# Products on the two halves of the PE array take turns in the state-space part of an 8-core macaron block

## The chip, the cores and the metric

One Trainium2 chip (trn2), all 8 of its cores. Each core computes one of the 8 sequences, with no exchange between cores. The metric is the device time of one execution in microseconds, that of the slowest of the 8 cores.

## The reference

`x` is 8 sequences of 1024 tokens with 128 channels. Three blocks are added to it in turn: half of a feed-forward block with ternary weights, a state-space mixer with a gated MLP behind it, and the feed-forward block once more. What the change touches lies in the mixer:

```python
def rmsnorm(x, w): return x * rsqrt(mean(x * x, -1) + EPS) * w
# L0_attn, u = layernorm(x), sequence of Lc = 1024 tokens, D = 128 channels
z = rmsnorm(u, pre_norm_w) @ in_proj_w.T
z_pre = causal depthwise convolution of z with short_w (3 taps) + short_b
x2, x1, v = split(z_pre, 3)
h = sum_s(residues[:, s] * exp(log_poles[:, s] * t))        # S = 16 poles a channel
xv = x1 * v
y = (causal long convolution of xv with h + xv * D_skip) * x2
y = y @ out_proj_w.T + u
zm = rmsnorm(y, post_norm_w)
mixer = y + (gelu(zm @ l1_w.T) * (zm @ l2_w.T)) @ l3_w.T
```

## The kernel before

Each core holds its whole sequence in SBUF, as 8 tiles of 128 tokens, and every engine has its program written out by hand in the order in which it runs. Engines meet at semaphores alone. The stages follow each other: feed-forward 1 (to about 29 us of the profiled core), the projections of the mixer (to about 40 us), the state-space part (to about 49 us), output projection and gated MLP (to about 69 us), feed-forward 2.

The long convolution is done in chunks of C = 32 tokens, NC = 32 chunks. The 128 channels lie in 4 quads of 32. `xvT[:, n, :]` holds, for channel n of each quad, the 32 tokens of a chunk on the partitions and the 32 chunks in the columns. PE does three groups of products:

- First group, the state products (line 503): for each channel n of 0 to 31, `v_mat[:, n, :]` (128 rows, 64 columns, float32) times `xvT[:, n, :]` (32 columns) gives what a chunk adds to the states of that channel, 4 quads x 16 states = 64 rows. Channel n is written as n = h * 16 + m. The products with h = 0 go to output partitions 0 to 63, so to the left half of the array's columns, those with h = 1 to partitions 64 to 127. `ps_state[g]` (bank 0 for g = 0, bank 7 for g = 1) takes m of 0 to 7 and m of 8 to 15. `group(g)` gives the order: all 8 channels of h = 0, then all 8 of h = 1. A float32 product stands in the trace as two matmuls, each with its own weight load, so this group has 64 of each.
- Second group (line 514): for each channel the product within the chunk, with full 128 x 128 float16 weights `t_mat`, in three parts (high x high, high x low, low x high), 96 matmuls into `ps_y`, which takes banks 1 and 2 (channels 0 to 15 and 16 to 31).
- Third group (line 527): the states before each chunk, times `q_mat`, added to `ps_y`. The states of h = 0 lie on partitions 0 to 63 and those of h = 1 on 64 to 127, so a product uses 64 rows of the array, the upper or the lower ones, and all 128 columns: 64 x 128 float16 weights, 31 moving columns, and three parts for each channel (`state_hi`, `state_lo`, `state_hi` again), 96 matmuls. `group(g)` gives the order here too.

Between the first and the third group DVE scans the states over the chunks (`scan(g)`, line 1049, after the semaphore `state_mm`), ACT takes their high part (line 750) and DVE the low part (`state_lo_part(g)`, line 1055). DVE's program there is: two `add_taps` (line 1041), `scan(0)`, `add_taps`, `scan(1)`, `state_lo_part(0)`, `add_taps`, `state_lo_part(1)`. Before the third group PE waits for the eight transfers that fill `q_mat` (semaphore `q_placed`, issued by SP) and for both scans, does 4 products with a constant (`keep_warm`, line 452) and, ahead of each half g of the group, waits for `state_split` and `state_rest` of that g. The last matmul of the group raises `conv_mm`: DVE transposes `ps_y` (line 1069), gates it (line 1076), and everything after that follows from it.

Of the kernel before, what the change touches and what calls it, by code (L numbers as in the profile page):

```python
# [28 lines left out]
NC = L // C  # L29
# [3 lines left out]
NM = C // 2  # L33
HALF = QUADS * S
# [23 lines left out]
def macaron_core(nc, x, w1t, w2t, smalls, pole_rows, residue_rows, mix_w, mlp_w, out):  # L58
    with ExitStack() as ctx:
# [46 lines left out]
        def parts(t):  # L106
            return t.bitcast(F16).rearrange("p n (t h) -> p n t h", h=2)

        imp_parts = impulse[:, :].bitcast(F16).rearrange("p (t h) -> p t h", h=2)
        q_parts, qm_parts, tm_parts = parts(q_pairs[:, :, :]), parts(q_mat[:, :, :]), parts(t_mat[:, :, :])  # L110
# [25 lines left out]
        ps_y = ctx.enter_context(nc.psum_tensor("banks12", [P, C, NC], F32))  # L136
# [130 lines left out]
            tiles = span(i)  # L267
            return (tiles,) if i < NB - 1 else tuple(slice(t, t + 1) for t in range(tiles.start, tiles.stop))

        def group(g):  # L270

            ms = range(g * NM // 2, (g + 1) * NM // 2)
            return [h * NM + m for h in range(2) for m in ms]

        def group_cols(g):
            return slice(g * NM // 2 * NC, (g + 1) * NM // 2 * NC)
# [53 lines left out]
        def _(pe):  # L330
# [166 lines left out]
            pe.wait_ge(v_placed, 16 * QUADS)  # L497
            pe.wait_ge(xvT_done, PIECES)
            for g in range(2):
                for n in group(g):  # L500
                    h, m = divmod(n, NM)
                    k = m % (NM // 2) * NC
                    last = pe.matmul(ps_state[g][h * HALF:(h + 1) * HALF, k:k + NC], v_mat[:, n, :],  # L503
                                     xvT[:, n, :], start=True, stop=True, skip_group_check=True)
                last.then_inc(state_mm, 1)
# [6 lines left out]
            for n in range(C):  # L512
                for part, rhs in ((0, xvT_hi), (0, xvT_lo), (1, xvT_hi)):
                    pe.matmul(ps_y[:, n, :], tm_parts[:, n, :, part], rhs[:, n, :],  # L514
                              start=n % NM == 0 and part == 0 and rhs is xvT_hi, stop=False, skip_group_check=True)
# [4 lines left out]
            for g in range(2):  # L520
                pe.wait_ge(state_split, g + 1)
                pe.wait_ge(state_rest, g + 1)
                for n in group(g):
                    h, m = divmod(n, NM)
                    half, before = slice(h * HALF, (h + 1) * HALF), slice(m * NC, (m + 1) * NC - 1)
                    for part, rhs in ((0, state_hi), (0, state_lo), (1, state_hi)):
                        last = pe.matmul(ps_y[:, n, 1:NC], qm_parts[half, m, :, part], rhs[half, before],  # L527
                                         start=False, stop=True, skip_group_check=True)
            last.then_inc(conv_mm, 1)

            def project_out(p):
# [846 lines left out]
```

## Time and profile before

| | us |
|---|---|
| median of 3 runs | 85.61 (85.15 to 86.0) |
| the profiled execution | 85.76 |
| span of its slowest core, 7 | 83.9 |
| spans of all cores | 81.6 to 83.9 |

| engine of core 7 | busy us | share of the span |
|---|---|---|
| PE, matmuls | 71.2 | 85% |
| PE, weight loads | 60.2 | 72% |
| DVE | 66.6 | 79% |
| ACT | 51.2 | 61% |
| POOL | 40.5 | 48% |

The span runs from the first to the last instruction of a core; the execution's own time is 1.8 us longer. The matmuls of PE overlap each other, so that its busy time is not the time that its work needs: what counts is how far apart they start. In the state-space part single matmuls last 172 to 223 ns, but the first group starts 64 of them within 3.0 us and the third 96 within 2.2.

### The profile page before, as it was taken

To read this page: it belongs to the slowest core of one execution; us is meant where nothing else is said; L and a number is where in the kernel's file an instruction comes from. 1 tells how busy PE (TensorE), PEld (TensorE's weight loads), DVE (VectorE), ACT (ScalarE), POOL (GpSimd) and SP (SyncE) were. 2 spreads that over 40 slices of the span, in tenths; PEclk is the share of its full clock that TensorE was granted. 3 is DMA by queue.
4 is the path that set the end of the run, shared out by engine and by line. 5 is a ranking of instruction groups with operands and counts; after the bars stand their busy time and mean duration, and the time that the engine had idled before them with its cause. 6 is when DMAs were issued, how large, how long until landed. Compare 5 with 4: busy or idle time off the path is not lost.

```text
span 83.9 us, 2103 instructions; the slowest of 8 cores (81.6 to 83.9 us)
## 1 busy us (share of the span) xinstructions
PE 71.2 (85%) x760; PEld 60.2 (72%) x760; DVE 66.6 (79%) x213; ACT 51.2 (61%) x133; POOL 40.5 (48%) x62
## 2 busy tenths in 40 slices
PE   3860995599999999998899985959989999999960
PEld 2400862279999999786899963839979999688840
DVE  5854699999779998866998078898799978997770
ACT  3813593868389999668959101645541689858700
POOL 6653049876084649989400003392512304977800
DMA  1249974600000000556220000000000000002203
GB/s 26 71 107 373 354 272 60 77 4 12 4 8 0 0 0 4 89 90 110 43 50 8 0 8 0 4 0 0 0 12 0 0 0 0 0 0 66 66 11 114
DMA packets 12678, 4.29 MB, mean 51 GB/s; under 512 B 10998, under 2 KB 11896, under 8 KB 12668
## 3 DMA queue, kind: packets, MB, share of 16 engines
q1 hardware_dynamic: 12660, 4.15, 19.6%
q8 instruction: 6, 0.10, 0.5%
q10 hardware_dynamic: 8, 0.01, 0.2%
q14 instruction: 4, 0.03, 0.1%
HBM read 3.07 MB, written 0.56 MB: 43 GB/s over the span
## 4 chain that ended last, share of the span: by engine, by line
PE 53%; DVE 19%; issue 10%; POOL 8%; DMA 4%; ACT 4%; POOLq 0%; DVEq 0%; ACTq 0%
PE bank L383 9%; DMA xres<-x 4%; PE bank L503 4%; PE bank L575 4%; PE bank L334 3%; POOL rstd L1198 3%; PE banks L355 3%; PE banks L514 3%; PE bank L413 3%; PE bank L412 3%; PE bank L416 3%; DVE bn L818 3%; PE banks L527 3%; PE banks L356 3%; POOL r_z L1198 3%
## 5 line engine op out<-in xcount | busy, mean ns | idle before, releaser
L1198 POOL TENSOR_TENSOR rstd<-var,mhalf 128x2 f32<-128x2 f32 x12 | 9.2, 763 | 21.6 <-DVE var L832 16.4
L383 PE MATMUL bank<-w_wide,h 128*128 128x128 f32 x64 | 11.6, 309 | 0.0
L1198 POOL TENSOR_TENSOR r_z<-z_ss,mhalf 128x2 f32<-128x2 f32 x4 | 2.9, 714 | 14.8 <-DVE sq L1090 10.2
L650 ACT ACTIVATE h<-banks,small_in 128x256 f32<-128x256 f32 x20 | 8.3, 480 | 2.5 <-PE banks L356 2.5
L383 PEld LDWEIGHTS bank<-w_wide,h 128*128 128x128 f32 x64 | 9.5, 214 | 0.1
L778 ACT ACTIVATE g<-bank 112x256 f32<-112x256 f32 x12 | 4.6, 383 | 6.2 <-PE bank L563 5.5
L841 DVE TENSOR_SCALAR xn<-xres,mv,rstd 128x128 f32<-128x128 f32 x16 | 7.2, 492 | 1.2 <-POOL rstd L1198 0.8
L355 PE MATMUL banks<-xnT_hi,w 128*128 128x256 f16 x24 | 7.0, 319 | 1.1 <-DVE xnT_lo L857 1.0
L452 PE MATMUL bank<-ones_h 128*128 128x256 f16 x29 | 6.3, 362 | 1.3 <-DVE ones_h L958 1.3
L356 PE MATMUL banks<-xnT_lo,w 128*128 128x256 f16 x24 | 7.1, 321 | 0.0
L561 PE MATMUL bank<-zT_hi,l_hi 128*112 128x256 f16 x24 | 6.6, 274 | 0.0
L562 PE MATMUL bank<-zT_lo,l_hi 128*112 128x256 f16 x24 | 6.5, 272 | 0.0
L563 PE MATMUL bank<-zT_hi,l_lo 128*112 128x256 f16 x24 | 6.5, 272 | 0.0
L575 PE MATMUL bank<-mlpw,gg 112*128 112x128 f32 x48 | 6.1, 277 | 0.3 <-DVE gg L1113 0.3
L372 PE MATMUL bank<-w,h_hi 128*128 128x128 f16 x32 | 5.9, 224 | 0.5 <-DVE h_lo L867 0.4
L818 DVE BATCH_NORM_STATS2 bn<-xres 128x6 f32<-128x128 f32 x24 | 5.8, 281 | 0.4 <-DMA xres<-x 0.2
L575 PEld LDWEIGHTS bank<-mlpw,gg 112*128 112x128 f32 x48 | 5.7, 192 | 0.6 <-DVE gg L1113 0.6
L373 PE MATMUL bank<-w,h_lo 128*128 128x128 f16 x32 | 5.9, 222 | 0.0
L867 DVE TENSOR_TENSOR h_lo<-h,h_hi 128x256 f16<-128x256 f32 x9 | 5.1, 572 | 0.4 <-ACT h_hi L653 0.3
L412 PE MATMUL bank<-xinT_hi,wk_hi 128*128 128x256 f16 (+1 forms) x24 | 5.4, 266 | 0.0
L413 PE MATMUL bank<-xinT_hi,wk_lo 128*128 128x256 f16 (+1 forms) x24 | 5.4, 265 | 0.0
L1113 DVE TENSOR_TENSOR gg<-bank,g 112x256 f32<-112x256 f32 x12 | 4.9, 417 | 0.6 <-ACT g L778 0.4
(171 smaller groups left out, 225.7 us busy)
## 6 DMA issues: line engine op xcount, KB each, us to landing
mlpw<-mlp_w SPq DMA_DIRECT2D x1, 592.0 KB, 8.1
mixw<-mix_w SPq DMA_DIRECT2D x1, 576.0 KB, 7.0
t_mat<-impulse_dram SPq DMA_DIRECT2D x4, 128.0 KB, 4.3
out<-xres SPq DMA_DIRECT2D x3, 128.0 KB, 2.1
xres<-x SPq DMA_DIRECT2D x2, 128.0 KB, 4.3
w_raw<-w1t SPq DMA_DIRECT2D x1, 256.0 KB, 5.9
w_raw<-w2t SPq DMA_DIRECT2D x1, 256.0 KB, 6.1
res_rows<-residue_rows SPq DMA_DIRECT2D x1, 256.0 KB, 6.2
```

Of the source, the lines that this page charges most:

```text
L355: pe.matmul(o, w1[:, cut], xnT_hi[:, n % 2, :], start=True, stop=False)
L356: pe.matmul(o, w1[:, cut], xnT_lo[:, n % 2, :], start=False, stop=True).then_inc(up_done, 1)
L383: pe.matmul(o, h32[:, n % 2, f, cut], w2_wide[:, f - 1 if f else 0, :], start=False, stop=False)
L412: pe.matmul(o, wk_hi[:, k, wc], xinT_hi[:, at.start + k:at.stop + k], start=k == 0, stop=False)
L413: pe.matmul(o, wk_lo[:, k, wc], xinT_hi[:, at.start + k:at.stop + k], start=False, stop=False)
L561: pe.matmul(o, l12_hi[:, m, :], zT_hi[:, i % 2, :], start=True, stop=False)
L562: pe.matmul(o, l12_hi[:, m, :], zT_lo[:, i % 2, :], start=False, stop=False)
L575: last = pe.matmul(o, gg[:, i, f, cut], l3[:, f, :], start=f == 0, stop=f == NG - 1)
L650: act.activation(h32[:, n % 2, f, :], ps, ACT.Gelu, bias=bias).then_inc(gelu_done, 1)
L818: last = dve.bn_stats(bn[:, which, t, :], xres[:, t, :])
L841: last = dve.tensor_scalar(dst[:, t, :], xres[:, tile, :], mv[:, which, tile, 0:1], rstd[:, which, tile:tile + 1], ALU.subtract, ALU.mult)
L1198: return pool.tensor_tensor(dst[:, at], src[:, at], mhalf[:, at], ALU.pow)
```

## The change

Both groups that use half of the array take the two halves in turn. In the first group the order of the channels changes from (h = 0: m = 0 to 7), (h = 1: m = 0 to 7) to m = 0 with h = 0, m = 0 with h = 1, m = 1 with h = 0 and so on. As each float32 product is two matmuls, two of one half are followed by two of the other. In the third group the halves take turns within each of the three parts, so that each matmul is followed by one on the other half. The products, their operands, the places of their results, the waits and the number of instructions stay. The second group is not touched, and no other engine's program changes.

```diff
--- before.py
+++ after.py
@@ -267,10 +267,10 @@
             tiles = span(i)
             return (tiles,) if i < NB - 1 else tuple(slice(t, t + 1) for t in range(tiles.start, tiles.stop))
 
-        def group(g):
+        def interleaved(g):
 
             ms = range(g * NM // 2, (g + 1) * NM // 2)
-            return [h * NM + m for h in range(2) for m in ms]
+            return [h * NM + m for m in ms for h in range(2)]
 
         def group_cols(g):
             return slice(g * NM // 2 * NC, (g + 1) * NM // 2 * NC)
@@ -497,7 +497,7 @@
             pe.wait_ge(v_placed, 16 * QUADS)
             pe.wait_ge(xvT_done, PIECES)
             for g in range(2):
-                for n in group(g):
+                for n in interleaved(g):
                     h, m = divmod(n, NM)
                     k = m % (NM // 2) * NC
                     last = pe.matmul(ps_state[g][h * HALF:(h + 1) * HALF, k:k + NC], v_mat[:, n, :],
@@ -520,12 +520,13 @@
             for g in range(2):
                 pe.wait_ge(state_split, g + 1)
                 pe.wait_ge(state_rest, g + 1)
-                for n in group(g):
-                    h, m = divmod(n, NM)
-                    half, before = slice(h * HALF, (h + 1) * HALF), slice(m * NC, (m + 1) * NC - 1)
+                for m in range(g * NM // 2, (g + 1) * NM // 2):
+                    before = slice(m * NC, (m + 1) * NC - 1)
                     for part, rhs in ((0, state_hi), (0, state_lo), (1, state_hi)):
-                        last = pe.matmul(ps_y[:, n, 1:NC], qm_parts[half, m, :, part], rhs[half, before],
-                                         start=False, stop=True, skip_group_check=True)
+                        for h in range(2):
+                            half = slice(h * HALF, (h + 1) * HALF)
+                            last = pe.matmul(ps_y[:, h * NM + m, 1:NC], qm_parts[half, m, :, part],
+                                             rhs[half, before], start=False, stop=True, skip_group_check=True)
             last.then_inc(conv_mm, 1)
 
             def project_out(p):
```

PE's program, in the third group, from its first matmul on, before. L527 is the product of line 527, `banks` is `ps_y`, and a count at the end of a row stands for equal rows that follow each other:

```order
L452 MATMUL bank<-ones_h 128x256 x4
L527 MATMUL banks<-state_hi,q_mat 128x31
L527 MATMUL banks<-state_lo,q_mat 128x31
L527 MATMUL banks<-state_hi,q_mat 128x31 x2
L527 MATMUL banks<-state_lo,q_mat 128x31
L527 MATMUL banks<-state_hi,q_mat 128x31 x2
L527 MATMUL banks<-state_lo,q_mat 128x31
L527 MATMUL banks<-state_hi,q_mat 128x31 x2
L527 MATMUL banks<-state_lo,q_mat 128x31
L527 MATMUL banks<-state_hi,q_mat 128x31 x2
```

Each channel brings `state_hi`, `state_lo`, `state_hi`; between two channels of the same half the last of one and the first of the next stand as x2. The same place in the changed program:

```order
L452 MATMUL bank<-ones_h 128x256 x4
L528 MATMUL banks<-state_hi,q_mat 128x31 x2
L528 MATMUL banks<-state_lo,q_mat 128x31 x2
L528 MATMUL banks<-state_hi,q_mat 128x31 x4
L528 MATMUL banks<-state_lo,q_mat 128x31 x2
L528 MATMUL banks<-state_hi,q_mat 128x31 x4
```

Here x2 of `state_lo` are the low parts of two channels, one on each half, and x4 of `state_hi` are the last pair of two channels and the first pair of the next two. In the first group the rows read the same before and after (16 products into bank 0, then 16 into bank 7), as only the channel's number differs from one row to the next.

## Rows read from the trace of the kernel before

**Rows 1.** Chain that ended last, core 7: start us, us, what

```profile
40.20 3.27 PE bank L503 x64
43.47 2.50 PE banks L514 x96
...
46.41 2.28 PE banks L527 x95
```

**Rows 2.** Time line of PE, core 7, first group: start, us, engine, line, operation

```profile
40.20 0.80 PE L503 MATMUL bank<-xvT,v_mat 128*64 128x32 f32 x11 [0.74 <-DVE xvT L954]
...
43.40 0.19 PE L514 MATMUL banks<-xvT_hi,t_mat 128*128 128x32 f16 x1
```

**Rows 3.** Windows of 10 ns on line 503, PE, core 7: matmuls in flight (x)

```profile
40.50:40.51 0.01, 0.01 (x4) 1.00 0.36 64
...
41.08:41.09 0.01, 0.01 (x8) 1.00 0.28 51
```

**Rows 4.** Time line of PE, core 7, third group

```profile
46.78 0.20 PE L527 MATMUL banks<-state_hi,q_mat 64*128 64x31 f16 x2
46.83 0.17 PE L527 MATMUL banks<-state_lo,q_mat 64*128 64x31 f16 x1
46.85 0.20 PE L527 MATMUL banks<-state_hi,q_mat 64*128 64x31 f16 x3
46.90 0.17 PE L527 MATMUL banks<-state_lo,q_mat 64*128 64x31 f16 x2
46.93 0.20 PE L527 MATMUL banks<-state_hi,q_mat 64*128 64x31 f16 x3
```

**Rows 5.** Time line of DVE, core 7

```profile
40.77 0.41 DVE L1031 TENSOR_TENSOR xvT_lo<-xvT,xvT_hi 128x256 f16<-128x256 f32 x1
...
43.79 0.68 DVE L1049 TENSOR_TENSOR_SCAN state<-decay_c,bank 128x256 f32<-128x256 f32 x1
...
45.37 0.42 DVE L1055 SCALAR_TENSOR_TENSOR state_lo<-state,state_hi 128x256 f16<-128x256 f32 x1
```

**Rows 6.** DMA queues, core 7, 43 to 48 us in 40 slices

```profile
GB/s 82 78 49 4 42 74 81 55 10 0 0 0 0 131 0 0 0 0 0 0 0 0 0 0 0 0 0 0 0 0 0 0 0 0 0 0 0 0 0 0
...
q8 instruction: 1, 0.02, 1.8%
```

**Rows 7.** Time line of PE, cores 0 and 1, where the third group goes on

```profile
46.18 0.20 PE L527 MATMUL banks<-state_hi,q_mat 64*128 64x31 f16 x2 [0.35 <-issue]
46.73 0.20 PE L527 MATMUL banks<-state_hi,q_mat 64*128 64x31 f16 x2 [0.89 <-issue]
```

**Rows 8.** Windows on line 527, PE, core 0: length, busy (x matmuls), clock, DMA

```profile
44.20:45.90 1.70, 1.56 (x62) 1.00 0.00 0
46.17:46.39 0.22, 0.21 (x11) 1.00 0.00 0
```

**Rows 9.** DMA queues, core 1, 42.3 to 46.3 us in 40 slices

```profile
GB/s 0 0 0 0 164 0 0 0 0 0 0 0 0 0 0 0 0 0 0 0 0 0 0 0 0 0 0 0 0 0 0 0 0 0 0 0 0 0 0 0
...
q8 instruction: 1, 0.02, 3.9%
```

**Rows 10.** Spans of the cores

```profile
core 1: 83.4 us, clock 0.938
...
core 3: 81.6 us, clock 1.000
...
core 7: 83.9 us, clock 1.000
```

**Rows 11.** Matmuls of line 527, first core 3, then core 1: first and last start

```profile
L527 PE MATMUL banks<-state_hi,q_mat x64: 172/173/188, 44.0 to 46.2; 64*128 64x31 f16 x64
L527 PE MATMUL banks<-state_hi,q_mat x64: 172/173/188, 44.3 to 47.5; 64*128 64x31 f16 x64
```

**Rows 12.** Windows of all engines, first core 1, then core 7; after POOL the clock

```profile
49.00:55.00 6.00, 5.38 (x26) 4.72 (x24) 5.19 (x17) 2.26 (x13) 2.73 (x4) 0.51 0.00 1
60.00:70.00 10.00, 9.69 (x88) 9.35 (x88) 9.02 (x33) 5.30 (x13) 2.45 (x4) 1.00 0.01 2
```

## The prediction

> **What bounds the kernel now.** I read the chain that ended last first. From 40.2 to 48.7 us it is PE without a break: the first group takes 3.27 us of it, the second 2.50, the third 2.28 [rows 1]. Time taken out of these groups is time off the chain until something else is late, so the next question is how PE paces them. The time line gives it: the first 11 matmuls of the first group cover 0.80 us and one lasts 0.22, so ten steps take 0.58 us, 58 ns each [rows 2]. At that pace 64 would take 3.7 us, yet the second group starts 3.20 us after the first [rows 2]. Somewhere PE goes faster. Windows of 10 ns show where: 4 matmuls are in flight at 40.50, but 8 at 41.08 [rows 3]. 223 ns divided by 4 is 56 ns a step, by 8 it is 28. The 16 matmuls of h = 0 are through at about 41.1, so the fast stretch is where the two halves meet. There are three such places in the group (after 16, 32 and 48 matmuls), and what is missing is 3.74 - 3.20 = 0.54 us, 0.18 at each, some six to seven steps of half the length.
>
> The third group shows why. In the program `state_lo` comes once in three. In the time line it is alone at 46.83, but x2 at 46.90, with x3 of `state_hi` on both sides [rows 4]. Two `state_lo` next to each other belong to two channels, the last of h = 0 and the first of h = 1: PE has started the next half's products beside the last of this half. Until then three matmuls take 0.07 to 0.08 us (46.78 to 46.85, hi, hi, lo), 25 ns each; the five from 46.90 on start within 0.08 us [rows 4], near a pair every 25 ns. So a matmul and a weight load of one half wait for each other, those of two halves don't, and PE looks some three matmuls ahead for one that may go. The change puts a product of the other half within that reach throughout.
>
> **Part 1, the first group.** Nothing is added. 64 matmuls at 58 / 2 = 29 ns are 1.87 us instead of 3.20 [rows 2, 3]. Two of one half stand ahead of two of the other, which is within the three that PE looks ahead, so I take 29 and keep 43 (only every second step shortened, 2.8 us) as the upper bound; the shortest step that I can read is 223 / 8 = 28 ns. Gain 1.33 us, bounds 0.4 and 1.4; the second group would start at 42.07 on core 7. Its last operand from DVE is there at 40.77 + 0.41 = 41.2 [rows 5], so it isn't late.
>
> *A rule against it.* Where the halves meet in the first group 8 matmuls are in flight for 4 [rows 3]. The Trainium skill (TensorE: Matmul & The Clock Gate, section "The mechanism") says that a weight load overlaps matmuls in flight only where the row group differs; these products use all rows and differ in columns alone. By that rule the group would get no overlap at all and take 3.7 us. The trace disagrees at every meeting of the halves, and I go by the trace; a group without overlap is part of rival B.
>
> **Part 2, the second group.** Untouched: 2.4 us, from 43.40 to 45.8 (45.96 in the chain less the 0.18 of one matmul) [rows 1, 2]. It would now end at 44.5. Then PE waits for the transfers of `q_mat`, whose bytes stop in the ninth slice, at 44.1 us [rows 6], and for the second scan, at 43.79 + 0.68 = 44.47 [rows 5]. Both are just in time. DVE stands in its own program until then, not in a wait for PE: the first group's last result is there at 43.4 [rows 2], the scan of it starts at 43.79. So DVE gains nothing from an early first group. With the constant products (0.53 us as before) the third group starts at 45.05.
>
> **Part 3, the third group.** A pair each 25 ns is 12.5 ns a matmul: 48 of them, the half g = 0, end at 45.65. The half g = 1 needs the second low part of the states: 45.37 + 0.42 = 45.79 [rows 5], so it starts at about 45.85 and PE waits 0.2 us where it waited for nothing. Last start 45.85 + 0.60 = 46.45, against 48.5 before (48.69 in the chain less the 0.17 of one matmul [rows 1, 4]). That would be 2.05 us.
>
> What keeps it from that is the supply of instructions. On cores 0 and 1 PE stops in the third group for "issue", 0.35 and 0.89 us, and goes on at 46.18 and 46.73 [rows 7]; on core 0 62 matmuls are done by then [rows 8]. A transfer of kind instruction starts at about 42.75 on core 1 and holds one of the 16 DMA engines for 3.9% of 16 x 4 us, 2.5 us [rows 9], until 45.25; PE goes on 1.5 us later. I read this as the piece of program that begins with the 63rd matmul. On core 7 it starts in slice 14, at 44.7, and takes 1.8% of 16 x 5, 1.44 us [rows 6]; add 1.45 and it is there at 47.6, while the 63rd matmul started at about 47.75. So before the change core 7 just escaped. The transfer starts 1.3 us after the second group does (44.7 against 43.4), and I let it move along: 42.07 + 1.3 + 1.44 + 1.45 = 46.26. PE would be at the 63rd matmul at 46.03 and wait 0.2 us; 34 more at 12.5 are 0.43: last start 46.69. Gain 48.5 - 46.7 = 1.8 us. If the transfer takes 2.5 us, as on core 1, it is 47.75 and 0.75 us.
>
> Can instructions be fed at 12.5 ns at all? After the stop on core 0 11 matmuls start within 0.22 us [rows 8], when there was none in stock: 20 ns or less each. At 20 the rest after the 63rd takes 0.68 instead of 0.43, 0.25 us more. I take 12.5 up to the wait, and put 0.2 us of the rest on the total.
>
> *A second rule.* Of the third group the pace in one half is 25 ns, and pairs start together where the halves meet [rows 4]. The Trainium skill (same page, section "Wait — 56ns, not 53.3ns?") gives about 25 ns between starts as the least that a small matmul can have. By it the third group would take 96 x 25 = 2.4 us; that is rival A.
>
> **The sum.** Core 7: 1.8 less 0.2 is 1.6 us. After the third group nothing hides or adds: on core 3 the span ends 81.6 - 46.2 = 35.4 us after the last start of line 527, on core 7 83.9 - 48.5 = 35.4 [rows 10, 11]. ACT and POOL have nothing of their own in that wait. Profiled execution 85.76 - 1.6 = 84.2; the median of the three runs is 0.15 lower, so 85.61 - 1.6 = 84.0 us. Of the 8 cores, those with a stop gain the whole of part 1 and 34 faster matmuls, 1.3 + 0.4 = 1.7 us, if the transfer takes as long as now.
>
> **Rivals.**
> A. Only the first group gains. Starts in the third group never get closer than 25 ns in the long run, as a pair is paid back by the feed of instructions. For: on a long stretch no row shows less. Against: the 11 matmuls within 0.22 us [rows 8]. Third group 2.4 us for 2.16: 45.05 + 2.4 = 47.4, 1.1 us before 48.5. 84.5 us.
> B. The overlap is a one-time loan. Matmuls go ahead of others only from a stock that has built up, and in steady turns each waits for its predecessor: 58 and 25 ns throughout, and the gain of the present meetings is lost. +0.5 in the first group, +0.2 in the third: 86.3 us, no change by measure. Against: all meetings look alike, and the one on core 0 comes ten matmuls after PE had no stock.
> C. The clock. On core 1 the granted clock is 0.51 from 49 to 55 us, so nearly all the time at the lower of its two levels, 1.2 GHz, [rows 12], after PE had stopped for 0.89 us [rows 7]. It cost little there: 83.4 - 47.5 = 35.9 us from the last start of line 527, for 35.4 on core 3 [rows 10, 11], because PE waits for others then. Denser groups leave PE the same waits but less work before them. If the fall comes on the slowest core in the stretch where PE is busy 9.69 of 10 us [rows 12], each us at the lower level costs nearly one: it cancels the gain from 1.6 us on, and 3.4 us of it give 85.6 - 1.6 + 3.4 = 87.4 us. Slower.
> D. The change does nothing, since PE sorts its queue by itself. Against: 4 in flight outside the meetings [rows 3]. 85.6 us.
>
> **How the numbers follow.** Main forecast 0.70, A 0.12, B 0.06, C 0.05, D 0.03; 0.04 for the instruction transfer being so late that less than 0.86 us is left. A measurement of this kernel tells about 1%, 0.86 us, from no change (its runs lie 85.15 to 86.0). Faster: 0.70 + 0.12 = 0.82; within 1%: 0.06 + 0.03 + 0.04 = 0.13; slower: 0.05. The range goes from 83.2 (2.05 us, and 0.35 for the spread of the runs) to 85.2 (transfer at 2.5 us as on core 1, 84.9, and a little spread); it holds A too.
>
> **What would show it.** Right: the first group lasts 1.9 us with 7 or 8 in flight throughout; the third group shows `state_lo` x2 everywhere; PE stops in it twice, at its middle for `state_lo` of line 1055 and after the 62nd matmul for "issue"; the last start of line 527 is 6.5 us after the first of line 503 (8.3 before), and the end 35.4 us after that. Wrong: 4 in flight in the first group (B), 25 ns steps in the third (A), a lower clock behind 60 us (C), or an "issue" of over 1 us on the slowest core.

## The result, and the profile after

| | before | after |
|---|---|---|
| median of 20 runs each, same chips | 85.25 us (84.23 to 86.32) | 84.45 us (83.32 to 86.29) |
| the profiled execution | 85.76 us | 84.24 us |
| span of its slowest core | 83.9 us (core 7) | 82.5 us (core 5) |

The ratio after to before is 0.9885, with a 95% interval from 0.9848 to 0.9922: 0.98 us less, between 0.66 and 1.30. In some executions of either kernel the cores of one die all take longer; the ratios, here and below, leave these out. The forecast was 84.0 us in a range from 83.2 to 85.2, from a gain of 1.6 us. The time lies in the range, but the gain is 0.6 of the one forecast, and most of this part is about the other 0.4.

The chain that ended last, on core 5 of the changed kernel (start us, us, what):

```profile
40.26 2.06 PE bank L503 x64
42.32 2.50 PE banks L514 x96
44.82 0.46 PE bank L452 x4
45.28 0.70 PE banks L528 x48
...
46.00 0.34 PE banks L528 x14
46.34 0.23 issue
46.58 0.61 PE banks L528 x34
```

The first group takes 2.06 us of the chain for 3.27 [rows 1]. The third takes 1.9 us for 2.28, and is broken twice: after 48 matmuls, where it waits for the low part of the states, and after 14 more for "issue". Windows of 10 ns on line 503, core 5, show 8 matmuls in flight at each of three places, for 4 with a peak of 8 before [rows 3]:

```profile
40.60:40.61 0.01, 0.01 (x8) 1.00 0.14 26
41.20:41.21 0.01, 0.01 (x8) 1.00 0.21 38
41.60:41.61 0.01, 0.01 (x8) 1.00 0.36 64
```

And the time line of PE at the start of the third group, core 5, shows the pairs that stood only where the halves met [rows 4]: `state_lo` x2 every time, 6 matmuls in 0.07 to 0.08 us.

```profile
45.21 0.19 PE L528 MATMUL banks<-state_hi,q_mat 64*128 64x31 f16 x2
45.25 0.18 PE L528 MATMUL banks<-state_lo,q_mat 64*128 64x31 f16 x2
45.28 0.20 PE L528 MATMUL banks<-state_hi,q_mat 64*128 64x31 f16 x4
45.33 0.18 PE L528 MATMUL banks<-state_lo,q_mat 64*128 64x31 f16 x2
45.35 0.20 PE L528 MATMUL banks<-state_hi,q_mat 64*128 64x31 f16 x4
```

So both groups do what was forecast. What the other cores did with it is the more telling part. Spans and clock of four of them, to be held against [rows 10]:

```profile
core 0: 82.3 us, clock 0.959
...
core 2: 82.1 us, clock 0.958
...
core 4: 79.2 us, clock 0.977
core 5: 82.5 us, clock 1.000
```

From the records of all eight cores, in us after the first start of line 503 of that core ("rest" is from the last start of the third group to the end of the span):

| core | third group starts | its last start | stop for issue | wait for `q_mat` | rest |
|---|---|---|---|---|---|
| before, 2, 3, 6, 7 | 6.15 | 8.3 | none | none | 35.4 to 35.5 |
| before, 0, 1, 4, 5 | 6.15 | 8.8, 9.3, 9.1, 8.8 | 0.5, 1.1, 0.8, 0.6 | none | 35.6 to 35.9 |
| after, 4 | 4.96 | 6.4 | none | none | 35.4 |
| after, 1, 5, 6 | 4.95 | 6.7, 6.7, 6.5 | 0.3, 0.4, 0.1 | none | 35.5, 35.5, 36.0 |
| after, 2, 3 | 4.95 | 8.1, 7.3 | 1.7, 0.9 | none | 36.0, 36.6 |
| after, 0, 7 | 6.4 | 7.6, 7.6 | none | 1.5 | 36.0, 36.0 |

At best the way from the first to the third group's end is 1.9 us shorter, on the average of the cores 1.6 us (8.66 to 7.10), and on the cores that wait longest (0 and 7, 3, 2) 0.7, 1.0 and 0.2 us shorter than the 8.3 of a core without a stop before. Time lines of PE show both waits, the first on core 2, the second on core 0:

```profile
45.63 0.21 PE L528 MATMUL banks<-state_lo,q_mat 64*128 64x31 f16 x2 [1.55 <-issue]
44.56 0.61 PE L452 MATMUL bank<-ones_h 128*128 128x256 f16 x4 [1.31 <-DMA q_mat<-q_pairs]
```

The instruction transfer of core 2, 40.5 to 45.5 us in 40 slices, has its 16 KB in the tenth slice, at 41.7 us, and holds one of 16 DMA engines for 3.1% of 16 x 5 us, 2.5 us, as the one of core 1 before did [rows 9]. PE goes on at 45.63, 1.45 us after its end:

```profile
GB/s 17 75 79 66 23 9 66 81 71 163 11 0 0 0 0 0 0 0 0 0 0 0 0 0 0 0 0 0 0 0 0 0 0 0 0 0 0 0 0 0
...
q8 instruction: 1, 0.02, 3.1%
```

The wait for `q_mat` is bound up with the same transfer. On cores 0 and 7 the instruction transfer began 1.0 to 1.1 us after the issue of the last of the eight transfers, on the other six cores 1.6 to 2.2 us after it. On these two the last one took 3.7 and 3.4 us to land, for 2.1 to 2.2 on the others, and landed 1.1 us after the end of the instruction transfer. The rows of core 0 show it: in the slices from 40 to 46 us the 16 KB stand in the thirteenth, and a last few bytes of `q_mat` come at 43.3 to 43.8 us, when the instruction transfer ends (43.4).

```profile
GB/s 11 69 77 56 15 41 79 69 25 20 79 78 147 9 60 73 53 19 0 0 0 0 2 6 6 0 0 0 0 0 0 0 0 0 0 0 0 0 0 0
```

```profile
DMA to landing us min/median/max: 2.2/2.4/3.7
```

The nine cores of e3 and e5 below that wait for `q_mat` are alike: there the last landing comes 1.1 to 1.3 us after the end of the instruction transfer. No experiment changed that transfer alone, so this is a reading of the times, not a test.

The last column is what I had hardly counted on. Windows from 46 to 54 us, core 0 and then core 5 (after POOL the granted clock):

```profile
46.00:54.00 8.00, 7.50 (x71) 6.13 (x63) 6.22 (x21) 1.92 (x10) 2.52 (x4) 0.57 0.01 3
46.00:54.00 8.00, 5.99 (x81) 4.37 (x81) 6.01 (x21) 3.07 (x15) 2.40 (x4) 1.00 0.01 3
```

Core 0 had waited for 1.3 us and runs most of these 8 us at the lower level, 1.2 GHz; core 5 had not. In this execution all four cores with a wait of 0.9 us or more have such a stretch, the other four have none, and before it was core 1 alone, with the longest stop. Its price can be read 25 us after the last start of the third group, on DVE: the cores with a stretch are 0.4 to 0.6 us late there. The last column holds two more differences, which have nothing to do with the clock (last section); so core 6 ends at 36.0 at the full clock, and core 3 at 36.6.

### The profile page after: what moved, and what is told of

Its sections match the earlier page's. It is cut to its first block, busy times and chain, and to the rows that moved or that the text cites. A ratio compares the mean times of both kernels' runs of the same rounds, so it can differ in the third digit from the quotient of the medians.

```text
span 82.5 us, 2103 instructions; the slowest of 8 cores (79.2 to 82.5 us)
## 1 busy us (share of the span) xinstructions
PE 70.0 (85%) x760; PEld 58.4 (71%) x760; DVE 66.5 (81%) x213; ACT 51.2 (62%) x133; POOL 40.4 (49%) x62
## 4 chain that ended last, share of the span: by engine, by line
PE 52%; DVE 22%; issue 10%; POOL 9%; ACT 4%; POOLq 0%; DVEq 0%; ACTq 0%
PE bank L383 10%; PE bank L576 4%; PE bank L334 3%; POOL rstd L1199 3%; PE banks L514 3%; PE bank L412 3%; PE bank L413 3%; PE bank L416 3%; PE banks L355 3%; POOL r_z L1199 3%; DVE bn L819 3%; PE bank L503 2%; PE banks L356 2%; DVE quad_of L966 2%; DVE h_lo L868 2%
## 5 line engine op out<-in xcount | busy, mean ns | idle before, releaser
L1199 POOL TENSOR_TENSOR r_z<-z_ss,mhalf 128x2 f32<-128x2 f32 x4 | 2.9, 714 | 13.3 <-DVE sq L1091 8.7
L868 DVE TENSOR_TENSOR h_lo<-h,h_hi 128x256 f16<-128x256 f32 x9 | 5.8, 647 | 0.4 <-ACT h_hi L654 0.3
```

The source lines that it names most:

```text
L868: dve.tensor_tensor(h_lo[:, n % 2, f, :], h32[:, n % 2, f, :], h_hi[:, n % 2, f, :], ALU.subtract)\
L1199: return pool.tensor_tensor(dst[:, at], src[:, at], mhalf[:, at], ALU.pow)
```

## The experiments

The numbers are ratios to the kernel before on the same chip, with their 95% intervals, and in us of its 85.3 to 85.5. Each experiment that has "both" starts from the changed kernel.

**e1, the first group alone.** The order of the third group is put back.

```diff
             for g in range(2):
-                for n in group(g):
+                for n in [h * NM + m for m in range(g * NM // 2, (g + 1) * NM // 2) for h in range(2)]:
                     h, m = divmod(n, NM)
                     k = m % (NM // 2) * NC
```

> The halves take turns in the first group only. Theory (each group gains by itself, and the instruction transfer for the 63rd matmul of the third group follows the start of the second group): first group 1.99 us instead of 3.20, third group at the old 25 ns a matmul, last start of line 527 7.1 us after the first of line 503 (8.3 before, 6.4 at best with both changes), few and short stops for issue; 0.9 to 1.2 us less than before. If the third group's change brings nothing (rival A) this kernel is as fast as the one with both. If the first group's change brings nothing because other waits follow, it is as slow as before.

Measured: 0.986 (0.979 to 0.993), 1.2 us. Line 527 on core 0:

```profile
L527 PE MATMUL banks<-state_hi,q_mat x64: 172/173/187, 43.4 to 45.5; 64*128 64x31 f16 x64
```

The first start of line 503 is 38.4 there, so the third group begins 4.96 us after it and ends 7.1 us after it, on six of eight cores; two have a stop of 0.5 us and the lower clock behind it. On those six it is the expected number. The ratio rests on two of the seven executions, of 84.17 and 84.19 us; the other five took 85.1 to 86.4 us, no less than the kernel before (median 85.28). So the cores show what the first group gains, and the time of the whole kernel is uncertain; whether this change alone keeps as much as both together (e3, 0.9911) can't be told from it.

**e2, the third group alone.**

```diff
-                for n in interleaved(g):
+                for n in [h * NM + m for h in range(2) for m in range(g * NM // 2, (g + 1) * NM // 2)]:
```

> The halves take turns in the third group only. Theory: the second group starts as late as before, the instruction transfer too, so that PE reaches the 63rd matmul some 0.6 us earlier than before but has to wait for it: stops after the 62nd on most cores, where half of them had one before; the last start of line 528 comes 7.6 to 8.0 us after the first of line 503 without a long transfer, 0.3 to 0.5 us less than before. Without the supply theory the gain would be the full 0.9 us of the third group. Rival A: no gain.

Measured: 0.9922 (0.9883 to 0.9961), 0.7 us. All eight cores stop after the 62nd matmul, by 0.2 to 0.6 us, where four did before (0.5 to 1.1 us), and the last start comes 7.5 to 7.9 us after the first of line 503. On core 5, windows on line 528 and the longest wait of PE there:

```profile
44.60:45.98 1.38, 0.94 (x62) 1.00 0.00 0
```

```profile
PE banks L528 <- issue: 0.4, 1, 0.4
```

62 matmuls take 0.8 us (44.71 to 45.47 in the records), then nothing starts until 46.05. The two changes by themselves would save 1.2 and 0.9 us of PE; against the 8.3 us of a core without a stop e2 keeps 0.4 to 0.8 of its 0.9, and the stop takes the rest.

**e3, both again**, the changed kernel without an edit, beside e1, e2 and e4.

> The changed kernel again, beside the others on one chip: 0.7 to 1.2 us less than before. Of the 8 cores most stop for issue after the 62nd matmul of the third group, by 0.1 to 1.7 us. Theory of the clock: cores with a wait of over 0.8 us between the first group and the end of the third show a stretch at the lower clock behind it and end about 0.55 us later after their last matmul of line 528 than those without (36.0 us for 35.45).

Measured: 0.9911 (0.9867 to 0.9955), 0.8 us, the same as in the first comparison. The cores were spread more widely than I had expected: three stopped for issue (0.1, 0.1 and 1.2 us), and five waited for `q_mat`, by 1.2 to 2.4 us. The part on the clock held only in part: of the six cores with a wait of over 0.8 us four had a stretch at the lower clock. The profiled execution took 85.25 us, 1 us above the median of 84.29, so that I draw nothing else from it.

**e4, both, and the boundary of the instruction pieces moved.** 64 small products of 25 ns early on, where PE waits anyway:

```diff
             keep_warm(ps_x2, 8)
+            for _ in range(64):
+                pe.matmul(ps_x2[:, 0:C], ones_h[:, 0:P], ones_h[:, 0:C], start=True, stop=True)
             pe.wait_ge(quad_ready, 1)
```

> The changed kernel with 64 small products with a constant (32 columns) added early on, where PE waits for the first tiles anyway. They move every boundary between two transfers of instructions 64 products forward, so that the one in the third group (before its 63rd matmul) comes to lie just before that group, and its transfer is asked for at the first group. Supply theory: no stop inside the third group on any core; last start of line 530 6.4 us after the first of line 503 except where the q_mat transfers are late; fewer cores at the lower clock; 0.4 to 0.8 us less than with both changes alone, so 1.4 to 1.8 us less than before. If the stops have another cause (the length of the queue, a port), they stay after the 62nd matmul and the time is that of both changes or slightly more.

Measured: 0.9815 (0.9767 to 0.9862), 1.6 us. No core stops for issue inside the third group, and what is left is the wait at its middle. Five have their last start after 6.34 us, three later (6.6, 6.9, 7.1) after a wait for `q_mat`; no core has the lower clock behind the state-space part. Line 530 on core 4, whose first start of line 505 (503 before the edit) is 39.65:

```profile
L530 PE MATMUL banks<-state_hi,q_mat x64: 172/173/188, 44.6 to 46.0; 64*128 64x31 f16 x64
```

**e5, the boundary moved by 12.** The edit of e4 with `range(12)`.

> As e4, but 12 small products instead of 64. Supply theory: the boundary between two transfers moves by exactly 12 products, so that PE stops after the 50th matmul of the third group and no longer after the 62nd, on the cores where its transfer is slow. If the stop belongs to the place in the work (a wait, a full queue), it stays after the 62nd.

One execution. The four cores that didn't wait for `q_mat` all stop after the 50th matmul, by 0.20 to 0.24 us, none after the 62nd. Windows on line 530, core 0: the first 48 matmuls, then two more by 43.50 after the wait at the middle, still 50 at 43.58, and 52 at 43.62.

```profile
42.50:43.36 0.86, 0.77 (x48) 1.00 0.00 0
43.36:43.50 0.14, 0.13 (x2) 1.00 0.00 0
42.50:43.62 1.12, 0.98 (x52) 1.00 0.00 0
42.50:43.58 1.08, 0.96 (x50) 1.00 0.00 0
```

62 less 12 is 50: the stop belongs to a place in the program, not to one in the work. A full queue or a port would have left it after the 62nd, as the 12 products had long been done. The length of these short stops is another matter. The instruction transfers of the four cores ended 4.3 to 4.7 us after the first start of line 503, so that with 1.45 us more PE would go on between 5.7 and 6.2; it went on at 5.94 to 5.99 on all four, whether the transfer took 0.9 or 1.3 us. The rule of the 1.45 us holds for the longer stops (1.3 to 1.6 us for all of 0.2 us and more in before, in the changed kernel and in e2).

**e6 and e11, turns of 12 and of 6.** The third group of e4, with the halves changing after four and after two channels (k = 4, 2):

```diff
-                for m in range(g * NM // 2, (g + 1) * NM // 2):
-                    for part, rhs in ((0, state_hi), (0, state_lo), (1, state_hi)):
-                        for h in range(2):
+                for m0 in range(g * NM // 2, (g + 1) * NM // 2, k):
+                    for h in range(2):
+                        for m in range(m0, m0 + k):
+                            for part, rhs in ((0, state_hi), (0, state_lo), (1, state_hi)):
```

> As e4, but in the third group the halves change after 12 matmuls (four channels) instead of after each. Theory of the reach (PE starts up to three matmuls of the next half beside the last three of this one): 7 changes of half save 75 ns each on 96 steps of 25 ns, so each half g of the group takes 0.95 to 1.05 us from its first to its last start, about 1.9 us together (0.6 and 1.2 with turns after each matmul). If PE had a longer reach (12 or more), it would take as little as with turns after each; if the overlap needed neighbours in the program, only the one pair at a change would be short: 2.2 us together.

> As e6, but the halves change after 6 matmuls (two channels). Theory of the reach of three: the last three of one half run beside the first three of the next and its last three beside the following ones, so nearly all overlap: 0.65 to 0.75 us for each half g of the third group, as with turns after each matmul and in spite of the six in a row. If the gain grew simply with the number of changes (15 for 7 in e6), it would be 1.3 us saved in all, 0.5 us or less for each half.

With 12 the group goes from 4.95 to 6.80 us, 1.85 us in all; with 6 from 4.96 to 6.39, 1.43 us, 0.12 of it the wait at the middle; with turns after each it was 1.38 with a wait of 0.19 (e4). With the waits left out that is 1.19, 1.31 and 1.85 us: six of one half in a row cost 0.1 us over turns after each, twelve cost 0.7. The reach of three gives these numbers: each change of half saves three steps of 25 ns, 75 ns. From 95 x 25 ns, 2.375 us, three changes (before) leave 2.15, seven (e6) 1.85 and fifteen (e11) 1.25 us. Measured are 2.15, 1.85 and, on the three cores of e11 without a wait at the middle, 1.26 to 1.27. So e11 saves the same for each change as e6, and what it shows is that six in a row are short enough for nearly all of them to overlap. The time line of e6, core 0, shows the reach at work; `state_lo` x2 stands only where the halves meet:

```profile
42.93 0.17 PE L531 MATMUL banks<-state_lo,q_mat 64*128 64x31 f16 x1
42.96 0.20 PE L531 MATMUL banks<-state_hi,q_mat 64*128 64x31 f16 x3
43.01 0.17 PE L531 MATMUL banks<-state_lo,q_mat 64*128 64x31 f16 x2
43.03 0.20 PE L531 MATMUL banks<-state_hi,q_mat 64*128 64x31 f16 x3
43.08 0.17 PE L531 MATMUL banks<-state_lo,q_mat 64*128 64x31 f16 x1
```

**e7 and e8, another layout of `q_mat`**, to take the wait for it away: `q_pairs` as `[P, C, NM]` and `q_mat` as `[P, P, NM]`, in e8 with the 64 products of e4.

```diff
-                    sp.dma_start(q_mat[rq, :, q * C:(q + 1) * C], q_pairs[rq])
+                    sp.dma_start(q_mat[rq, q * C:(q + 1) * C, :], q_pairs[rq])
```

> The changed kernel with q_pairs and q_mat stored channel last, so that each of the 8 transfers into q_mat moves 16 pieces of 2 KB instead of 256 of 128 bytes; the products read their weights at a step of 64 bytes instead of 4. Theory: no core waits for q_mat (up to 2.4 us in e3), since SP needs far less than 0.6 us to issue one; the instruction transfer after the 62nd matmul is still late on some cores; 0.2 to 0.6 us less than both changes alone. Rival: the wider step slows the weight loads of the third group (93 ns each now, a pair per 25 ns), which would show in their duration and cost up to 1.2 us.

> e7 with the 64 small products of e4. Theory: with neither the instruction transfer nor q_mat late, every core reaches the last start of the third group 6.34 us after the first of the first group, no core falls to the lower clock in the state-space part, and the kernel takes 1.7 to 2.2 us less than before, the least of all versions.

Measured: 1.0072 (1.0036 to 1.0108) and 1.0059 (1.0020 to 1.0098), 0.6 and 0.5 us slower than before. My theory failed in three places. Line 531 of e7, core 0:

```profile
L531 PEld LDWEIGHTS banks<-state_hi,q_mat x64: 137/166/187, 45.0 to 47.9; 64*128 64x128 f16 x64
L531 PE MATMUL banks<-state_hi,q_mat x64: 204/209/231, 45.0 to 47.9; 64*128 64x31 f16 x64
```

A weight load at a step of 64 bytes lasts 166 ns for 93, and the group takes 2.9 us for 1.4: the rival, and at more than the price that I gave it. The steps of 31 ns with the halves in turn, for 12.5, also bear out that the weight loads set the pace. And of what I had built on, SP still needs 0.59 us to issue one transfer (its rows for `q_mat` below, core 2 of e7; min, median, max), though it has 16 pieces instead of 256:

```profile
L323 SPq DMA_DIRECT2D q_mat<-q_pairs x8: 560/589/1512, 35.8 to 41.2; - x8
```

The long waits for `q_mat` are gone all the same (on all 16 cores the constant products start 4.5 to 4.7 us after the first of line 503, for 4.4 without any wait). In e7 the last transfer lands 1.9 to 2.0 us after its issue, for 2.1 to 2.2 in the kernel before, and 3.5 us after the first product at the latest. The third miss is the clock. I expected no core of e8 at the lower level, but seven of eight have such a stretch behind the state-space part, in e7 as in e8, though PE waits for `q_mat` by 0.3 us at most there and stops nowhere in the third group. So a long wait isn't what it takes.

**e9, the kernel before with the 64 products of e4.**

> The kernel before with the 64 small products of e4 alone. Supply theory: the stops in its third group (0.5 to 1.1 us on four of eight cores) go, and every core has its last start of line 529 8.3 us after the first of line 503. The slowest core is often one without a stop, so the time falls by 0 to 0.5 us: most of what e4 gained over both changes alone is then due to the changed order needing its instructions sooner, and only the rest to the move of the boundary by itself. If this kernel is as fast as e4, the change of order is worth nothing.

Measured: 1.002 (0.9986 to 1.0053), no change. All stops are gone and all eight cores have their last start 8.30 us after the first of line 503 (core 3: first start 39.20, line 529 below). So the moved boundary is worth nothing measurable to the old order and some 0.8 us to the new one (e4 against e3).

```profile
L529 PE MATMUL banks<-state_hi,q_mat x64: 172/173/187, 45.3 to 47.5; 64*128 64x31 f16 x64
```

**e10, e4 with half of the transfers into `q_mat` issued by ACT.**

```diff
+        def place_q(queue, h, quads):
+            for q in quads:
+                rq = slice(h * HALF + q * S, h * HALF + (q + 1) * S)
+                queue.dma_start(q_mat[rq, :, q * C:(q + 1) * C], q_pairs[rq]).then_inc(q_placed, 16)
...
+            place_q(sp, 0, range(QUADS))
...
+                if i == 1:
+                    act.wait_ge(q_zeroed, 1)
+                    act.wait_ge(q_ready, 1)
+                if i < 3:
+                    place_q(act, 1, range(2 * i - 2, 2 * i))
```

> e4, with four of the eight transfers into q_mat (those of h = 1) issued by ACT, two and two, where it waits for PE (0.8 and 1.2 us), instead of all eight by SP. Theory: SP is done with its part 2.4 us earlier, no core waits for q_mat (0.4 to 1.0 us on three of eight in e4), the last start of the third group comes 6.34 us after the first of the first on every core, and the kernel takes 0 to 0.4 us less than e4. Rival: two issues of 0.6 us do not fit into the first idle stretch of ACT, its copies come later, and the projections of PE wait for them: the first product of line 503 starts 0.4 us or more later and the time is that of e4 or more.

Measured: 0.9729 (0.9627 to 0.9831), 2.3 us (median 83.36 us for 85.47 of before beside it). That is more than the 0 to 0.4 us over e4 that I expected, but the interval is wide, rests on three of six executions and overlaps that of e4 (0.9767 to 0.9862), which ran on another chip: that it is faster than e4 is not shown by the times. Every one of the eight cores starts the third group 4.95 us after the first and has its last start at 6.33 to 6.34 us. The issues of core 0, from ACT and from SP:

```profile
L290 ACTq DMA_DIRECT2D q_mat<-q_pairs x4: 593/626/696, 31.7 to 34.8; - x4
L290 SPq DMA_DIRECT2D q_mat<-q_pairs x4: 609/786/1042, 34.5 to 37.2; - x4
```

SP issues its last at 37.2 us here, 1.3 us before the first product of line 503; on core 5 of the changed kernel it was at 42.1, 1.9 us after it. The rival isn't quite out: the first product starts at 38.9 us on the average of the cores, for 38.6 in e4, and single cores lie 2 us apart in either.

## Where the prediction was right and where it fell short

- *A matmul and a weight load of one half wait for each other, those of two halves don't; a reach of three.* Right as far as the times can tell, at four settings (three changes of half, seven, fifteen and all). The two rules of the Trainium skill that I weighed against the trace both would have given another time. TensorE: Matmul & The Clock Gate, section "The mechanism", has weight loads overlap only where the row group differs: the first group, whose halves differ in columns alone, went from 3.20 to 1.99 us. Section "Wait — 56ns, not 53.3ns?" has 25 ns as the least between two starts: 62 matmuls of the third group start within 0.77 us in e2, 12.6 ns apart. Within one half the trace agrees with the 25 ns (three matmuls in 0.07 to 0.08 us [rows 4]).
- *Part 1*, 1.87 us and a gain of 1.33: measured 1.99 and 1.21.
- *Part 2*: as forecast, the second group took 2.4 us and DVE gained nothing. "Both are just in time" is the step that failed. I took the landing of `q_mat` from core 7 alone, at 3.9 us after the first start of line 503. On other cores it is not in time: two of eight in the profile after, three in e4 and four in e5 waited for it, by 0.4 to 1.5 us, and five in e3, by 1.2 to 2.4 us. The trace of the kernel before had a sign of it: its last transfer landed at 4.6 us on cores 0 and 4 and at 4.8 on core 5, and the changed kernel asks for it at 4.4. What I had no idea of is that the landing itself can come more than 1 us later, by its times because of the instruction transfer, which moves forward with the second group. I named the wait and gave it no price and no share in the range's working.
- *Part 3*: a wait at the middle (0.2 us forecast, 0.19 measured) and then the instruction transfer. The mechanism, the place after the 62nd matmul and the 1.45 us are right, and e5 moved the stop as the theory said. The size of the term was taken from a transfer of 1.44 us. Eight cores drew from 0.9 to 2.5 us, and the slowest core of eight is not the median one. On core 2 the transfer took the 2.5 us that I had in the range, but it also began 1.7 us after the second group, for 1.3 assumed: a stop of 1.7 us, and a last start at 8.07 us where the working gives 7.55. The stop of over 1 us that I had named as a sign of being wrong came on this core and not on the slowest, which stopped by 0.4 us.
- *The sum.* 1.6 us was the price for a core like core 7, and such a core got it: the last to start, core 5 after, has a span 1.4 us shorter than core 7 had. The slowest core over 20 runs got 0.98.
- *Rival C*, the clock: it didn't turn the result, but it was there, at 0.4 to 0.6 us on four cores of the profile after, the four that had waited 0.9 us or more, and on the two of e1 that had stopped. I had it as an accident with a chance of 0.05 that decides late; it was a smaller charge on some cores, right behind the state-space part. What brings it stays open. In e5 four cores waited 1.1 to 1.2 us for `q_mat` and kept the full clock, and in e4 three waited up to 1.0 us and did too; in e7 and e8 fourteen of sixteen cores lost it without a wait of over 0.3 us. No run changed the wait and the clock apart from each other.
- *Rivals A, B and D* are out by the times of the groups: 1.99 us for 3.20 in the first (against B and D), and 1.2 us without a wait for 2.15 in the third (against A).
- *The end 35.4 us after the last start*: right for about half of the cores at the full clock; the others end up to 0.8 us later, for the two reasons below.

Where the expected gain went can be put together from e4, e10 and the changed kernel: 0.8 to 1.0 us are kept, and some 0.8 more come back when no instruction piece begins in the third group; the intervals of e3 and e4 don't overlap. When `q_mat` is on time too, all eight cores have their last start at 6.33 to 6.34 us, for 6.3 to 7.1 in e4; the 0.7 us that the ratio adds for it (2.3 in all) is within the width of the intervals, 0.4 to 0.9 us on either side.

## What to carry to other kernels

Small products that use half of the array should take turns between the halves; here they then cost about half: 12.5 to 13.3 ns for 25 on the two row halves in runs of one to six, 31 ns for 58 on the two column halves in runs of two. When a dense stretch of small matmuls gets faster, look at once at what feeds it: the instructions themselves come in pieces, whose transfer began 1.3 to 1.7 us after the second group before the change as after it. A piece that begins in the middle of the stretch can take back much of what the edit gains, and its transfer may hold up others that the stretch waits for; adding cheap instructions elsewhere moves it. And read a "just in time" on all cores of a profile, not on the slowest, as the slowest is another one once the wait is there.

## What the runs showed of the hardware that I had not expected

Beside the clock, the rest after the last start differs from core to core in two places. The first is 26 us after it. Two normalizations of DVE next to each other last 1.18 us together on core 6 of e4 and 0.67 on core 0, all of it in the second one (0.84 us for 0.33). POOL works beside them; its two operations of line 1219 last 1.29 us together on core 6 and 1.41 on core 0:

```profile
71.47 1.18 DVE L844 TENSOR_SCALAR xn<-xres,mv,rstd 128x128 f32<-128x128 f32 x2
71.90 1.29 POOL L1219 TENSOR_TENSOR h_lo<-h,h_hi 128x256 f16<-128x256 f32 x2
```

```profile
72.33 0.67 DVE L844 TENSOR_SCALAR xn<-xres,mv,rstd 128x128 f32<-128x128 f32 x2
72.76 1.41 POOL L1219 TENSOR_TENSOR h_lo<-h,h_hi 128x256 f16<-128x256 f32 x2
```

The second normalization starts 26.74 us (core 6) and 26.76 us (core 0) after the last start of the third group, the first of the POOL operations 26.83 and 26.85 us after it. Where DVE's is the long one, POOL's first lasts 0.67 us, and where DVE's is short, 0.78. So it looks as if one of the two holds the other up, and nothing in their starts says which it will be; no run here took them apart. A core with the long one is 0.46 us later from there on: four of eight in e4, two in the changed kernel, one in e9, none in before and in e5.

The second place is the last 7 us of the span, where cores differ by 0 to 0.6 us at the full clock (core 0 of before by 0.37). I didn't follow it up.
